# A two-layer state-space block in fp32 on one core: two buffers for the exponents' operand, four staging areas for a layer's weights

## The diff under test

Three parts, and small arrangements around them.

1. `rhs` gets two buffers, one for even and one for odd chunks. `moving` for chunk n waits for the matmul of n - 2 instead of n - 1, and POOL runs it one chunk further ahead.
2. In PE's body the exponents of an odd chunk are moved forward: in pair 0 from behind `outputs(0, 0)` to between `proj(0)` and `proj(1)`; in pair 1 from behind `outputs(1, 0)` to between `proj(3)` and `proj(4)`. `proj(5)` goes from before `states(1, 0)` to behind `outputs(1, 0)`. In ACT's body `decays(0, 1)` goes ahead of `z_read(0)` and `new_state(0, 0)`, and `decays(1, 1)` goes from behind `new_state(1, 0)` to behind `high_g(0)`; `new_state(1, 0)` goes ahead of `square_g(0)`.
3. At a layer's opening there are four staging areas: the halves of `zs`, `xc` and `g`. The 768 KB of shape constants are loaded behind the first four pieces. The first block's normalisation and transposes go ahead of the weights; PE's first projection waits for the eight `in_w` pieces only; ACT and DVE split the four `out_w` pieces behind the first block's `u_read` and `split_u`, and ACT waits for all of them before `step_exp`.

The column tiles `a_neg`, `ms`, `rr`, `spare`, `rstd` become views of one tile. The diff, cut to its core:

```diff
-        rhs = sb("rhs", [P, NH, CH], F32R)
+        rhs = sb("rhs", [P, 2, NH, CH], F32R)
         stage = [zs[:, k].rearrange("p k t -> p (k t)") for k in range(2)]
+        stage += [xc[:].rearrange("p k t -> p (k t)"), g[:].rearrange("p j k t -> p (j k t)")]
+        n_in, n_all = 2 * KD, len(pieces)
@@ SP
-            sp.dma_start(e[...][:, 0:K_ID], cst[:, 0:K_ID]).then_inc(s_cst, 16)
             for n, (kind, k, c0, w) in enumerate(pieces):
-                if n >= 2:
-                    sp.wait_ge(s_wlo, len(pieces) * layer + n - 1)
+                if n == 4:
+                    sp.dma_start(e[...][:, 0:K_ID], cst[:, 0:K_ID]).then_inc(s_shape, 16)
+                if n >= 4:
+                    sp.wait_ge(s_wlo, n_all * layer + n - 3)
-                sp.dma_start(stage[n % 2][:, 0:w], source).then_inc(s_stage[n % 2], 16)
+                sp.dma_start(stage[n % 4][:, 0:w], source).then_inc(s_stage[n % 4], 16)
@@ PE, exponents
-                                            rhs[:].rearrange("p h t -> p (h t)")[:, n * 512:(n + 1) * 512],
+                                            rhs[:, odd].rearrange("p h t -> p (h t)")[:, n * 512:(n + 1) * 512],
@@ PE, opening
-            pe.wait_ge(s_wlo, len(pieces) * (layer + 1))
-            pe.wait_ge(s_init, layer + 1)
-            pe.wait_ge(s_cst_copy, 3 * (layer + 1))
             input_T(b0, 0)
+            pe.wait_ge(s_wlo, n_all * layer + n_in)
@@ PE, body
                 exponents(b, s, 0, 0)
                 proj(0)
+                exponents(b, s, 0, 1)
                 proj(1)
                 states(b, s, 0, 0)
                 outputs(b, s, 0, 0)
-                exponents(b, s, 0, 1)
                 proj(2)
                 states(b, s, 0, 1)
                 outputs(b, s, 0, 1)
                 front(b, s, 1, n1)
                 exponents(b, s, 1, 0)
                 proj(3)
+                exponents(b, s, 1, 1)
                 proj(4)
-                proj(5)
                 states(b, s, 1, 0)
                 outputs(b, s, 1, 0)
-                exponents(b, s, 1, 1)
+                proj(5)
@@ PE, before loop
+            pe.wait_ge(s_wlo, n_all * (layer + 1))
+            pe.wait_ge(s_init, layer + 1)
+            pe.wait_ge(s_cst_copy, 3 * (layer + 1))
@@ ACT, opening: a_neg, then the pieces 0..n_in-1 (split_high), then
             u_read(b0, 0, (0, 1))
+            for n in range(n_in, n_all):
+                split_high(n)
+            act.wait_ge(s_wlo, n_all * (layer + 1))
             step_exp(b0, 0)
@@ ACT, body
                     conv_in(*nxt, 0)
+                decays(b, s, 0, 1)
+                if n1:
                     z_read(*nxt, 0)
                 new_state(b, s, 0, 0)
-                decays(b, s, 0, 1)
                 high_g(b, s, 0)
+                decays(b, s, 1, 1)
                 if n1:
                     z_read(*nxt, 2)
+                new_state(b, s, 1, 0)
                 square_g(b, s, 0)
                 if n1:
                     conv_in(*nxt, 2)
-                new_state(b, s, 1, 0)
-                decays(b, s, 1, 1)
@@ DVE, opening
-            nc.vector.tensor_copy(rhs[:]..., stage_c[:, K_RHS:K_LHS]).then_inc(s_cst_copy, 1)
-            nc.vector.tensor_copy(lhs[:]..., stage_c[:, K_LHS:K_ID]).then_inc(s_cst_copy, 1)
             norm_all(b0, 0)
+            for n in range(n_in):
+                split_low(n)
+            dve.wait_ge(s_shape, 16 * (layer + 1))
+            nc.vector.tensor_copy(rhs[:]..., stage_c[:, K_RHS:K_LHS].unsqueeze(1).broadcast_to([P, 2, NH * CH])
+                                  ).then_inc(s_cst_copy, 1)
+            nc.vector.tensor_copy(lhs[:]..., stage_c[:, K_LHS:K_ID]).then_inc(s_cst_copy, 1)
             split_u(b0, 0)
+            for n in range(n_in, n_all):
+                split_low(n)
@@ POOL, moving
-                pool.wait_ge(s_arg, n)
+                pool.wait_ge(s_arg, at_least_0(n - 1))
-                nc.gpsimd.tensor_tensor(rhs[0:32], cum[...]
+                nc.gpsimd.tensor_tensor(rhs[0:32, c % 2], cum[...]
@@ POOL, body
-                moving(b, s, 1)
+                moving(b, s, 2)
                 skip_term(b, s, 0)
-                moving(b, s, 2)
+                moving(b, s, 3)
                 if n2:
                     inv_std(*nxt2)
                 skip_term(b, s, 1)
                 gate(b, s, 0)
-                moving(b, s, 3)
+                if n1:
+                    moving(*nxt, 0)
                 squares(b, s, 0)
                 if n1:
-                    moving(*nxt, 0)
+                    moving(*nxt, 1)
@@ POOL, opening, before inv_std(b0, 1)
+                    pool.wait_ge(s_wlo, n_all * (layer + 1))
                     moving(b0, 0, 0)
+                    moving(b0, 0, 1)
```

More of the change, by code:

```diff
@@ L344, in mamba_layer @@
         small = sb("small", [P, NCST - K_ID])
-        a_neg = sb("a_neg", [P, 1])
+        columns = sb("columns", [P, 4 + NPAIR])
+        a_neg, ms, rr, spare = (columns[:, k:k + 1] for k in range(4))
+        rstd = columns[:, 4:4 + NPAIR]
         hn = sb("hn", [P, NPAIR, DM])
@@ L386, in mamba_layer @@
         ident, one = const(K_ID, P), const(K_ONE, 1)
-        s_cst, s_prm = sem("cst"), sem("prm")
-        s_stage = [sem("stage0"), sem("stage1")]
+        s_cst, s_prm, s_shape = sem("cst"), sem("prm"), sem("shape_cst")
+        s_stage = [sem(f"stage{k}") for k in range(4)]
         s_whi, s_wlo, s_wsc = sem("w_hi"), sem("w_lo"), sem("w_scaled")
@@ L678, in _, with split_high @@
             act.wait_ge(s_prm, 16 * (layer + 1))
[L679 to L683, removed]
+            act.wait_ge(s_cst, 16 * (layer + 1))
+            nc.scalar.activation(a_neg, prm_sb[:, C_ALOG:C_ALOG + 1], ACT.Exp).then_inc(s_aexp, 1)
+            def split_high(n):
+                kind, k, c0, w = pieces[n]
+                act.wait_ge(s_stage[n % 4], 16 * (n_all // 4 * layer + n // 4 + 1))
+                st = stage[n % 4][:, 0:w]
                 if kind == "out":
@@ L877, in _ @@
         def _(dve):
[L878 to L881, removed]
+            dve.wait_ge(s_cst, 16 * (layer + 1))
             eye = bti[:].rearrange("n c (a t) -> n (c a) t", a=2)
@@ L890, in _, with split_low @@
             dve.wait_ge(s_aexp, layer + 1)
[L891 to L894, removed]
+            nc.vector.tensor_scalar_mul(a_neg, a_neg, -1.0).then_inc(s_aneg, 1)
+            def split_low(n):
+                kind, k, c0, w = pieces[n]
+                dve.wait_ge(s_whi, n_all * layer + n + 1)
+                nc.vector.tensor_tensor(piece_at(n, wi_lo, wo_lo), stage[n % 4][:, 0:w],
                                         piece_at(n, wi_hi, wo_hi).bitcast(F32), ALU.subtract).then_inc(s_wlo, 1)
@@ L906, in row_stats @@
                 dve.wait_ge(s_bn, m + NPAIR)
-                nc.vector.memset(spare[:], 0.0)
+                nc.vector.memset(spare, 0.0)
                 for t in range(NPAIR):
@@ L1031, in mean_square @@
                 dve.wait_ge(s_rr, q)
-                nc.vector.tensor_scalar(ms[:], wide[:, 1, 0:1], 1.0 / DI, EPS, ALU.mult, ALU.add).then_inc(s_ms, 1)
+                nc.vector.tensor_scalar(ms, wide[:, 1, 0:1], 1.0 / DI, EPS, ALU.mult, ALU.add).then_inc(s_ms, 1)
             def finish(b, s, j):
@@ L1039, in finish @@
                 dve.wait_ge(s_res[j], 16 * (NB * b + s + 1))
-                nc.vector.scalar_tensor_tensor(out=res[:, j, :], in0=ring[:, bank(s, USE_O[j]), :], scalar=rr[:],
+                nc.vector.scalar_tensor_tensor(out=res[:, j, :], in0=ring[:, bank(s, USE_O[j]), :], scalar=rr,
                                                in1=res[:, j, :], op0=ALU.mult, op1=ALU.add
@@ L1090, in _ @@
             norm_all(b0, 0)
+            for n in range(n_in):
+                split_low(n)
+            stage_c = e[:].rearrange("p a h t -> p (a h t)")
+            dve.wait_ge(s_shape, 16 * (layer + 1))
+            nc.vector.tensor_copy(rhs[:].rearrange("p a h t -> p a (h t)"),
+                                  stage_c[:, K_RHS:K_LHS].unsqueeze(1).broadcast_to([P, 2, NH * CH])
+                                  ).then_inc(s_cst_copy, 1)
+            nc.vector.tensor_copy(lhs[:].rearrange("p c t -> p (c t)"), stage_c[:, K_LHS:K_ID]).then_inc(s_cst_copy, 1)
             split_u(b0, 0)
+            for n in range(n_in, n_all):
+                split_low(n)
             steps(b0, 0)
@@ L1109, in inv_std @@
                 pool.wait_ge(s_norm, NPAIR * m)
-                nc.gpsimd.tensor_tensor(rstd[:], mv[:, :, 1], const(K_EPS, 2), ALU.add).then_inc(s_var, 1)
+                nc.gpsimd.tensor_tensor(rstd, mv[:, :, 1], const(K_EPS, 2), ALU.add).then_inc(s_var, 1)
                 pool.wait_ge(s_var, m + 1)
-                nc.gpsimd.tensor_tensor(rstd[:], rstd[:], const(K_HALF, 2), ALU.pow).then_inc(s_rstd, 1)
+                nc.gpsimd.tensor_tensor(rstd, rstd, const(K_HALF, 2), ALU.pow).then_inc(s_rstd, 1)
             def moving(b, s, c):
                 n = 2 * NPAIR * (NB * b + s) + c
```

(6 more changed lines are left out.)

14 lines of the change are left out of this document (5 added, 9 removed).

## The program it belongs to

```python
res = h
h = layernorm(h) * ln_w + ln_b
z, xBC, dt = split(h @ in_w.T)               # 1024, 1024 + 2 * 64, 16 columns
dt = softplus(dt + dt_bias)                   # 16 heads
xBC = silu(conv1d(xBC, 4 taps) + conv_b)      # per channel, causal
xh, B, C = split(xBC)                         # xh: 16 heads of 64, B and C: 64 states
# per head, over tokens: state = exp(dt * A) * state + dt * x (outer) B ; y = state . C
y = y + D * xh
y = y * silu(z)
y = y * rsqrt(mean(y * y) + eps) * rms_w
h = y @ out_w.T + res
```

## The kernel as it stood

| | us |
|---|---|
| median of 3 runs (4614.64 to 4618.33) | 4615.42 |
| the profiled execution's own time | 4616.07 |
| its span, first to last instruction | 4614.2 |
| prologue (up to the first layer's first DMA) | 133.2 |
| layer 0, first DMA to layer 1's first DMA | 1894.8 |
| layer 1, first DMA to the channel mix's first DMA | 1905.7 |

### Its profile

How to read it: one execution, slowest core, us unless ns; L and a number is a source line. 1 busy time by engine, 2 the same in 40 slices (tenths; PEclk the granted TensorE clock), 3 DMA queues, 4 the chain that set the end, 5 groups by cost and what they waited for, 6 DMA issues and landing times. The chain is left out here.

```text
span 4614.2 us, 100057 instructions
## 1 busy us (share of the span) xinstructions
PE 4067.2 (88%) x38872; PEld 3615.4 (78%) x38872; DVE 3349.7 (73%) x5217; ACT 2923.4 (63%) x4904; POOL 2000.7 (43%) x1572
## 2 busy tenths in 40 slices
PE   4299999999999999948999999999999998599999
PEld 1288888888888888837888888888888887477777
DVE  8377777777878788745877777878787886466664
ACT  4366667666666666635767666666666665465664
POOL 7144444344434444422444344444444443466664
PEclk6699999999999999978999999999999999799999
DMA  8300100000000000020100000000000000322220
GB/s 314 120 17 32 37 30 29 29 29 29 29 29 29 29 29 29 24 86 18 39 27 31 29 29 29 29 29 29 29 29 29 29 29 22 122 87 87 84 89 37
DMA packets 108677, 221.05 MB, mean 48 GB/s; under 512 B 10760, under 2 KB 11272, under 8 KB 107272
## 3 DMA queue, kind: packets, MB, share of 16 engines
q1 hardware_dynamic: 108176, 214.25, 13.3%
HBM read 146.97 MB, written 67.24 MB: 46 GB/s over the span
## 5 line engine op out<-in xcount | busy, mean ns | idle before, releaser
L501 PE MATMUL l_ring<-l_u_hi,l_wi_lo 128*128 128x256 f32 x4608 | 1307.6, 284 | 14.9 <-DVE l_u_lo L922 8.6
L501 PE MATMUL l_ring<-l_u_lo,l_wi_hi 128*128 128x256 f32 x4608 | 1299.0, 282 | 0.0
L501 PE MATMUL l_ring<-l_u_hi,l_wi_hi 128*128 128x256 f32 x4608 | 1297.7, 282 | 0.0
L974 DVE SCALAR_TENSOR_TENSOR l_xc<-l_raw,l_prm,l_xc 128x256 f32<-128x256 f32 x1536 | 847.3, 596 | 106.1 <-ACT l_xc L751 88.0
L501 PEld LDWEIGHTS l_ring<-l_u_hi,l_wi_lo 128*128 128x128 f32 x4608 | 876.6, 190 | 26.7 <-DVE l_u_lo L922 9.4
L501 PEld LDWEIGHTS l_ring<-l_u_lo,l_wi_hi 128*128 128x128 f32 x4608 | 876.5, 190 | 9.0
L501 PEld LDWEIGHTS l_ring<-l_u_hi,l_wi_hi 128*128 128x128 f32 x4608 | 876.0, 190 | 0.0
L1120 POOL TENSOR_TENSOR l_rhs<-l_cum,l_small 32x1024 fp32r<-32x1024 f32 x256 | 496.3, 1939 | 513.9 <-PE l_wide L563 474.0
L1149 POOL TENSOR_TENSOR l_g<-l_g 128x512 f32<-128x512 f32 (+2 forms) x384 | 347.2, 904 | 794.6 <-ACT l_g L812 774.5
L1006 DVE TENSOR_TENSOR l_e<-l_e,l_ps_m 128x1024 f32<-128x1024 f32 x256 | 312.7, 1222 | 205.6 <-ACT l_e L800 201.6
L501 PE MATMUL l_ring<-l_wo_hi,l_g_lo 128*128 128x512 f32 x1024 | 411.5, 402 | 27.2 <-DVE l_g_lo L1026 26.2
(11 more groups left out here) (162 smaller groups left out, 8099.1 us busy)
## 6 DMA issues: line engine op xcount, KB each, us to landing
l_hn<-h_scratch SPq DMA_DIRECT2D x64, 512.0 KB, 4.0
l_res<-h_scratch SPq DMA_DIRECT2D x128, 256.0 KB, 3.8
h_scratch<-l_res SPq DMA_DIRECT2D x128, 256.0 KB, 2.1
m_rows<-in_x SPq DMA_DIRECT2D x16, 1024.0 KB, 9.4
h_scratch<-m_rows SPq DMA_DIRECT2D x16, 1024.0 KB, 7.1
f_x<-in_x SPq DMA_DIRECT2D x16, 1024.0 KB, 6.9
f_h<-h_scratch SPq DMA_DIRECT2D x16, 1024.0 KB, 8.8
out<-f_x SPq DMA_DIRECT2D x64, 256.0 KB, 2.0
```

Of the source, the lines that this page charges most:

```text
L501: last = nc.tensor.matmul(out, a, c, start=(k == 0), stop=(k == n - 1))
L974: ins = nc.vector.scalar_tensor_tensor(out=acc, in0=raw[:, (s + c) % 2, k, tap:tap + TB], scalar=prm_sb[:, w:w + 1], in1=acc, op0=ALU.mult ...
```

## Forecast, written ahead of the run

PE was taken to bound the loops, waiting on DVE's `matrices`; weight staging two pieces at a time bound the openings. Openings 52, bodies 18.6 and last bodies 3 make 73.6 us off: forecast 4542, range 4525 to 4555, chance 0.59.

## On the chip

Change in run time: -1.0%.

The changed kernel takes 4567.82 us (median of 4, 4565.36 to 4574.92), the kernel before 4615.39 on the same chip: ratio 0.9896, 95% interval 0.9882 to 0.9911. It is 47.6 us faster, where 73.6 were forecast. Its profiled execution took 4565.36 us, span 4563.6, so between the two profiles 50.7 us went.

What follows compares the result with a forecast made beforehand.

Steps and rivals of the forecast that it cites:

- The opening: From a layer's first DMA to `step_exp`: earlier weight pieces and projections gain 26.2 us in layer 0, 27.4 in layer 1.
- rival B: Opening: staging stays bound by transfers, weight pieces land more than 3 us apart, gain 30 us, 4564 us; chance 0.13.
- What comes back: Behind the opening's PE pause, projections 2 and 3 restart at 1.2 GHz: 0.8 us a layer charged, between 0 and 2.8.
- The body: Loop bodies: moving odd exponents forward gains 0.3 us in each of 62 bodies that project, 18.6 us (0 to 83).
- of the 1.45 us, 0.3 are left: In a body, `front(1)` starts 1.45 us earlier, but PE waits 1.15 for `x_read` before pair 1's odd exponents.
- The last bodies: Last body of each layer, without projections: the earlier exponents save some 1.5 us each, 3 us together.
- C: Loop gains nothing, because the new wait before pair 1's odd exponents is 0.3 us longer than forecast: 4560 us; chance 0.08.
- D: Loop: early `decays(0, 1)` does not bring DVE forward; 1.3 us lost a body, 81 us in all: 4641 us; chance 0.06.
- E: A wait at the opening still holds PE for all 12 pieces, body length unchanged: about 4615 us; chance 0.02.
- A: Loop: both PE waits go in full, 1.4 us in each of 62 bodies: 4473 us; chance 0.12.
- The lock between VectorE and GpSimd: At `steps` in the body: a later `moving` could hold DVE 1.9 us by the skill's rule, 0.3 by the rows.

Runs made afterwards that it cites:

- the fill: The changed kernel plus seven matmuls of 192 columns, result unread, ahead of each block's second `square_sum`: 4553.98 us, ratio 0.9864 to the kernel before.
- the loop alone: The kernel before with two operand buffers and the new orders on PE, ACT and POOL, but the old opening: 4626.24 us, ratio 1.0022.
- the version with two areas: The kernel before with only the new opening, using two staging areas in place of four: 4588.62 us, ratio 0.9935.

## Afterwards

### Why the prediction was right in part, step by step

**The opening: right, by its steps.** The changed kernel's opening on ACT, against the earlier trace rows:

```profile
139.91 1.16 ACT L694 ACTIVATE l_wi_hi<-l_zs 128x1152 fp32r<-128x1152 f32 x1 [2.96 <-DMA l_zs<-in_in_w]
147.51 1.16 ACT L694 ACTIVATE l_wi_hi<-l_zs 128x1152 fp32r<-128x1152 f32 x1 [2.14 <-DMA l_zs<-in_in_w]
153.39 1.16 ACT L694 ACTIVATE l_wi_hi<-l_g 128x1152 fp32r<-128x1152 f32 x1 [0.27 <-DMA l_g<-in_in_w]
168.00 1.06 ACT L694 ACTIVATE l_wo_hi<-l_g 128x1024 fp32r<-128x1024 f32 x1
170.35 0.47 ACT L722 ACTIVATE l_dtx<-l_ring,l_prm 128x256 f32<-128x256 f32 x1 [1.29 <-DVE l_wo_lo L901]
```

Piece 0 was to land at 139.4 (139.91), piece 4 at 147.6 (147.51), PE to start at 159.6 (160.66), `step_exp` to come at 169.7 (170.35). Pieces land 1.4 us apart at first and 2.2 after the reload; rival B (over 3 us apart) is out. DVE cast both copies of `rhs` in 1.22 us, not 1.38. The gain to `step_exp` is 25.6 and 26.8 us where 26.2 and 27.4 stood.

**What comes back: too high.** PE paused between projections 1 and 2 as foretold, and started again at the 1.2 GHz level: from 174.06 to 178 a product took 0.41 us, behind it 0.28. The first row is PE's, the second the window:

```profile
174.06 0.58 PE L502 MATMUL l_ring<-l_u_hi,l_wi_lo 128*128 128x256 f32 x1 [5.72 <-ACT l_raw L748]
174.00:178.00 4.00, 3.94 (x18) 3.94 (x19) 3.65 (x11) 3.20 (x6) 0.22 (x1) 0.50 0.00 0
```

But from `step_exp` to the first `mean_square` it took 78.5 and 79.6 us before, 78.1 and 79.1 after: nothing came back, where 0.8 a layer was charged. The openings together gave 53.2 us to that mark, forecast 52.

**The body: the mechanism right, the size wrong.** The step that failed is "of the 1.45 us, 0.3 are left". `states(0, 1)` came 1.01 us earlier (forecast 1.1), `front(1)` 1.33 (1.45), and the new wait at pair 1 cost the difference to 0.08, 1.25 (1.15). PE's wait itself was as foretold, 1.1 us from issue to issue; the other 0.15 lies in the new order of the same work behind it, which the prediction took at nothing. Each term was off by some 0.1 us, but the result is the small difference of two large terms, and it was then multiplied by 62: 5 us in place of 18.6. One of the 0.1 us has a cause in the rows. I took ACT's start behind projection 0 as the time when PE would ask for the odd exponents; PE asks earlier, and the wait at 1000.53, for an `x_read` that ended at 1000.41, is 0.2 us by the view and some 0.35 from issue to issue, in place of 0.1. Pair 0 a projection later took some 0.2 us off the body, which fits it.

**The falls of the clock: foreseen by no step.** Nine bodies 1.57 us longer are 14 us; the fill gave 13.8 back. No sentence of the prediction asks what the new order does to the clock in the loop. **The last bodies: too low.** Layer 1's last three intervals sum to 160.9 us before and 154.1 after, and layer 0's ends gave 4 us: 11 together, forecast 3. Bodies at a turn cost some 3 us more and one early slow body of before (57.05 us) is gone. In sum, against the forecast: 13.6 and 14 us missing, some 2 more at the turns, 8 more than forecast at the ends and 1 in the openings: 21 us. The gain between the profiles falls short of the forecast by 22.9, so some 2 us are not accounted for. That the time still lies close to the forecast is in part luck: 8 us from the ends, where the step was mis-sized, hide a part of what the body and the clock missed.

**The rivals.** The time is near B (4564) and C (4560), and it is C's result by a mechanism close to C's: the loop gained nothing. C had 0.08, and named the wait at pair 1 as too long, by 0.3 us; it was 0.1, with 0.1 at pair 0 and the clock beside it. B is out by the pieces, D by `states(0, 1)`, E by the opening. A (4473) is what the change would have been without pair 1's move: 4474.5. I set it aside because DVE's chain to `x_read` has no gap, which holds only if the exponents stand where they ask for `x_read` early; I never priced pair 1's moves apart from pair 0's, though the earlier trace rows shows a wait at pair 0 alone.

**The lock between VectorE and GpSimd: read wrongly.** The prediction spreads the delay of six taps evenly, 0.26 us each, and concludes that the rows show less than a lock for the whole instruction. One by one they show the whole of it. In the body before, POOL's sum and the tap that started inside it:

```profile
1050.42 1.28 POOL L1149 TENSOR_TENSOR l_g<-l_g 128x512 f32<-128x512 f32 x1 [2.25 <-ACT l_g L812]
1050.48 1.50 DVE L974 SCALAR_TENSOR_TENSOR l_xc<-l_raw,l_prm,l_xc 128x256 f32<-128x256 f32 x1
```

The sum ended at 1051.70 and the tap 0.28 us behind it, at 1051.98; a tap that meets nothing on POOL takes 0.47 to 0.49. All 254 taps of x in the kernel before that start inside a POOL instruction end 0.27 to 0.29 us after it, however long it is. The rule of the Trainium skill (SBUF — State Buffer, Who interferes with whom), that a VectorE instruction with two inputs in SBUF and a GpSimd one that reads SBUF shut each other out, agrees with this trace. Where the prediction looked for it, in `steps`, it did not come to a test: `moving(3)` ended at 1003.24, as foretold, and `steps` began at 1003.60, behind ACT. It shows 23 us later in the same body, where the second part of `lhs` starts inside a `moving` and takes 1.93 us in place of some 0.2:

```profile
1026.65 1.89 POOL L1137 TENSOR_TENSOR l_rhs<-l_cum,l_small 32x1024 fp32r<-32x1024 f32 x1
1026.69 1.93 DVE L967 TENSOR_SCALAR l_lhs<-l_cum 32x128 fp32r<-32x128 f32 x1
```

It happens in 64 blocks of 64, against 2 before and 2 with pair 0's move alone, so it came with pair 1's. PE's wait list has no wait that leads back to it, and no run separates what it costs; the 0.3 us that the prediction allowed for such a meeting was too little.

### What to carry to other kernels

Move the work whose wait the wait list shows, and price each half of a symmetric edit for itself: the half that answered to no wait cost 93 us here (62 bodies of some 1.25, and 14 in falls of the clock). Where a gain is the difference of two terms of 1.4 us and then multiplied by 62, its error is that of the terms times 62; take that as the range, and look for the order that avoids the second term. Check after each change whether the granted clock of the busy loop fell in places where it had not. And look at instructions that another engine may hold one by one: a mean over six hides that one of them stood for all of the other's time.

### What the runs showed of the hardware

The granted clock fell in a loop in which PE is 95% busy (1653.5 of 1741.2 us): behind pauses that add up to 1.06 us in 4, it was at half for some 3 us. Seven products without use, in the same place, kept it at 1.00 and were worth 13.8 us. Ahead of a turn it fell in every version without a fill in which pair 1's odd exponents stand earlier (the changed kernel, the loop alone, and the three with them behind projection 4), and in none of the five in which they stand as before. But the pause alone does not decide it. In the version with pair 0's move only, the same stretch has nearly the same pauses, 0.98 us in 4, and no fall:

```profile
1029.50:1033.50 4.00, 3.02 (x20) 2.27 (x19) 1.51 (x3) 3.12 (x5) 2.28 (x4) 1.00 0.00 0
```

And a fall behind such a pause is nothing new: the kernel before has one at layer 0's first turn, behind 0.96 us of pause (the body of 57.05; the version with two areas has it too, 57.10):

```profile
452.00:456.00 4.00, 3.04 (x14) 2.15 (x12) 2.64 (x4) 2.47 (x5) 2.82 (x3) 1.00 0.00 0
458.00:460.00 2.00, 2.00 (x9) 1.81 (x8) 1.79 (x3) 1.98 (x2) 0.28 (x1) 0.50 0.22 82
```

So the fill shows that without the pause there is no fall in this place; what else a fall wants stays open.

A VectorE instruction with two inputs in SBUF that starts inside a GpSimd instruction stood until that one had ended: so in 254 of 254 taps, with 0.28 us from the other's end to its own, where a free tap takes 0.48.

A wait in the view is shorter than what it costs: exponents held 0.2 us by the view were 0.35 late from issue to issue, and 0.94 was some 1.1. Products of a projection start 0.12 us apart and are shown 0.28 long, so the view's idle time begins late.
